# Scores in pairs on two row strips, further strips, and another order of GpSimd's low parts

## What was changed

The scores of the first attention are made for two heads at a time, their products alternating between two strips of 32 rows, and head h+1's scores no longer start before those of head h are read if h is odd. The products for relative positions and the selections of queries and keys are cut to strips of 64 rows, the position features to strips of 32 rows, in an order that alternates strips. GpSimd splits only the up weights of expert 0 before the features; it takes three of the four pairs of features' low parts instead of two, and puts the down weights of expert 0 in three pieces between the normalisations of probabilities. Two sums with biases move to later places in its program. Some `keep_warm` products are taken away and others are added. The diff, cut:

```diff
         LAST_BANK = 1
+        PIECE = 2 * CH
+        FIRST_W2 = HT * CH // PIECE
...
-                    sp.wait_ge(S["w2_loP"], e - 1)
+                    sp.wait_ge(S["w2_loP"], FIRST_W2 + e - 2)
...
-            pool.wait_ge(ld["xtok"], 16)
-            pool.wait_ge(ld["rows"], 16)
-            bproj = rows[:, R_BPROJ:R_BPROJ + CH].unsqueeze(1).broadcast_to([128, TT, CH])
-            pool.tensor_tensor(xb[:, :, :], xtok[:, :, :], bproj, ALU.add).then_inc(S["xb_done"], 1)
-
...
+            pool.wait_ge(ld["xtok"], 16)
+            pool.wait_ge(ld["rows"], 16)
+            bproj = rows[:, R_BPROJ:R_BPROJ + CH].unsqueeze(1).broadcast_to([128, TT, CH])
+            pool.tensor_tensor(xb[:, :, :], xtok[:, :, :], bproj, ALU.add).then_inc(S["xb_done"], 1)
...
-            def split_first(e):
-                zero_low(e)
-                if e == 0:
-                    pool.wait_ge(S["ln_xn"], TT)
-                split_w1(e)
-                if e == 1:
-                    pool.wait_ge(S["o1_ps"], HEADS1 // 2)
-                    pool.wait_ge(S["w1_lo"], 2 * (e + 1))
-                    pool.memset(xB_bias[REST:128, :].bitcast(fp32), 1.0).then_inc(S["ones_set"], 1)
-                    pool.wait_ge(S["ones_set"], 1)
-                pool.wait_ge(S["w2_hi"], e + 1)
-                low_part(e, W_DOWN, W_ALL, 128, "w2_loP")
-
-            split_first(0)
-            pool.wait_ge(S["x1_done"], TT)
-            bout = rows[:, R_BOUT:R_BOUT + CH].unsqueeze(1).broadcast_to([128, TT, CH])
-            pool.tensor_tensor(x1b[:, :, :], x1[:, :, :], bout, ALU.add).then_inc(S["x1b_done"], 1)
-
-            for r in range(2):
+            zero_low(0)
+            pool.wait_ge(S["ln_xn"], TT)
+            split_w1(0)
+            for r in range(3):
                 pool.wait_ge(S["rfhi_done"], r + 1)
                 h = slice(2 * r, 2 * r + 2)
                 pool.tensor_tensor(rf_lo[:, :, h, :], rfeat[:, :, h, :], rf_hi[:, :, h, :].bitcast(fp32), ALU.subtract).then_inc(S["rflo_done"], 1)
...
                 for j in range(2 if s < NB // 2 - 1 else 1):
                     b = 2 * s + j
                     pool.tensor_scalar(p1(s)[:, j, :], p1(s)[:, j, :], rrec1[:, b:b + 1], 1.0, ALU.mult, ALU.mult).then_inc(S["pn1_done"], 1)
+                if s < FIRST_W2:
+                    pool.wait_ge(S["w2_hi"], 1)
+                    low_part(0, W_DOWN + s * PIECE, W_DOWN + (s + 1) * PIECE, 128, "w2_loP")
+            pool.wait_ge(S["x1_done"], TT)
+            bout = rows[:, R_BOUT:R_BOUT + CH].unsqueeze(1).broadcast_to([128, TT, CH])
+            pool.tensor_tensor(x1b[:, :, :], x1[:, :, :], bout, ALU.add).then_inc(S["x1b_done"], 1)
             pool.wait_ge(S["score1_done"], NB // 2 + 1)
             pool.wait_ge(S["pn1_done"], NB - 1)
-            split_first(1)
+            pool.wait_ge(S["x1b_done"], 1)
+            zero_low(1)
+            split_w1(1)
+            pool.wait_ge(S["o1_ps"], HEADS1 // 2)
+            pool.wait_ge(S["w1_lo"], 4)
+            pool.memset(xB_bias[REST:128, :].bitcast(fp32), 1.0).then_inc(S["ones_set"], 1)
+            pool.wait_ge(S["ones_set"], 1)
+            pool.wait_ge(S["w2_hi"], 2)
+            low_part(1, W_DOWN, W_ALL, 128, "w2_loP")
...
-                act.wait_ge(S["u_ps"], (1, 4)[g])
+                act.wait_ge(S["u_ps"], (3, 6)[g])
...
-            for r in range(2, HEADS1 // 2):
+            for r in range(3, HEADS1 // 2):
...
             keep_warm(4, zeros[:, 0:128], zeros[:, 0:TOK], 7)
+            pe.wait_ge(ld["xT"], 16)
+            keep_warm(1, zeros[:, 0:128], zeros[:, 0:TOK], 7)
...
-            keep_warm(3, zeros[:, 0:128], zeros[:, 0:TOK], 7)
+            keep_warm(1, zeros[:, 0:128], zeros[:, 0:TOK], 7)
+            pe.wait_ge(S["gn_log"], 1)
+            keep_warm(1, zeros[:, 0:128], zeros[:, 0:TOK], 7)
...
-                q = (q0, q1v1[0:64, :])[g]
-                for it in range(TT):
-                    dst = bank[U_BANK[it]][:, 0:n] if g == 0 else bank[U_BANK[2]][:, it * TOK:it * TOK + n]
-                    mm(dst, q[:, it * 128:(it + 1) * 128], relx[g][:, :, :].rearrange("p a x -> p (a x)"), start=True, stop=True).then_inc(S["u_ps"], 1)
+                if g == 0:
+                    for n, (it, half) in enumerate(((0, 0), (1, 1), (0, 1), (1, 0))):
+                        r, heads = slice(64 * half, 64 * (half + 1)), slice(4 * half, 4 * (half + 1))
+                        if n == 2:
+                            pe.wait_ge(S["u_ps"], 2)
+                        dst = bank[U_BANK[it]][:, 0:RELTOK[0]].rearrange("p (x h) -> p x h", h=G0)[:, :, heads]
+                        last = mm(dst, q0[r, it * 128:(it + 1) * 128],
+                                  relx[0][r, :, :].rearrange("p a (x h) -> p (a x) h", h=G0)[:, :, heads], start=True, stop=True)
+                        last.then_inc(S["u_ps"], 1)
+                else:
+                    for it in range(TT):
+                        mm(bank[U_BANK[2]][:, it * TOK:it * TOK + n], q1v1[0:64, it * 128:(it + 1) * 128],
+                           relx[1][:, :, :].rearrange("p a x -> p (a x)"), start=True, stop=True).then_inc(S["u_ps"], 1)
 
 
             def select(t, src, dst, done):
-                m = src.shape[0]
+                r = slice(64 * (t % 2), 64 * (t % 2) + 64)
                 sel = K_SEL + 128 * (t % 2)
-                mm(dst, cst0[0:m, sel:sel + 128], src[:, :], start=True, stop=True).then_inc(S[done], 1)
+                mm(dst, cst0[r, sel:sel + 128], src[r, :], start=True, stop=True).then_inc(S[done], 1)
...
+            pe.wait_ge(S["u_act"], 1)
+            keep_warm(1, ident, cst0[:, 0:TOK], 6)
...
-            def score0(h):
-                t, r = h // 4, slice(32 * (h % 4), 32 * (h % 4 + 1))
+            def score_pair(p):
+                t = p // 2
                 pe.wait_ge(S["qparts_done"], t + 1)
                 pe.wait_ge(S["klo_done"], t + 1)
-                if h == 1:
+                if p == 0:
                     pe.wait_ge(S["nrm_done"], 4)
-                if h >= 2:
-                    pe.wait_ge(S["nscore_done"], TT * (h - 1))
-                for it in range(TT):
-                    q = qparts[t][r, it * 128:(it + 1) * 128]
-                    dst = halves(SCORE_BANK[h % 2], TOK)[:, it, :]
-                    mm(dst, q, khigh[t][r, :], start=True, stop=False)
-                    last = mm(dst, q, klow[t][r, :], start=False, stop=True)
-                last.then_inc(S["score_done"], 1)
+                else:
+                    pe.wait_ge(S["nscore_done"], TT * 2 * p)
+                for it in range(TT):
+                    for keys in (khigh, klow):
+                        for h in (2 * p, 2 * p + 1):
+                            r = slice(32 * (h % 4), 32 * (h % 4 + 1))
+                            last = mm(halves(SCORE_BANK[h % 2], TOK)[:, it, :], qparts[t][r, it * 128:(it + 1) * 128], keys[t][r, :],
+                                      start=(keys is khigh), stop=(keys is klow))
+                            if it == TT - 1 and keys is klow:
+                                last.then_inc(S["score_done"], 1)
...
-                if h < 3 or h % 2:
+                if h < 3 or h > 9:
...
-            pe.wait_ge(S["u_act"], 1)
-            keep_warm(2, ident, cst0[:, 0:TOK], 6)
+            keep_warm(3, ident, cst0[:, 0:TOK], 6)
             centred(4)
-            score0(0)
+            score_pair(0)
...
-                if h + 1 < HEADS0:
-                    score0(h + 1)
+                if h % 2 and h + 1 < HEADS0:
+                    score_pair((h + 1) // 2)
...
-            for h in range(HEADS1):
-                last = mm(bank[RF_BANK[h // 2]][:, (h % 2) * TOK:(h % 2 + 1) * TOK], wposx[:, h, :, :].rearrange("p i f -> p (i f)"), qpos[:, :], start=True, stop=True)
-                if h % 2:
-                    last.then_inc(S["rf_ps"], 1)
+            for odd in range(2):
+                for r in range(HEADS1 // 2):
+                    rows_of_pair = slice(32 * r, 32 * (r + 1))
+                    last = mm(bank[RF_BANK[r]][:, odd * TOK:(odd + 1) * TOK], wposx[rows_of_pair, 2 * r + odd, :, :].rearrange("p i f -> p (i f)"),
+                              qpos[rows_of_pair, :], start=True, stop=True)
+                    if odd:
+                        last.then_inc(S["rf_ps"], 1)
...
-                        pe.wait_ge(S["rflo_done"], 2)
-                        pe.wait_ge(S["rfeat_done"], HEADS1 + 2)
+                        pe.wait_ge(S["rflo_done"], 3)
+                        pe.wait_ge(S["rfeat_done"], HEADS1 + 1)
...
-            keep_warm(1, ident, cst0[:, 0:TOK], RF_BANK[0])
+            keep_warm(3, ident, cst0[:, 0:TOK], RF_BANK[0])
...
-                    pe.wait_ge(S["w2_loP"], e + 1)
+                    pe.wait_ge(S["w2_loP"], FIRST_W2 + e)
...
```

More of the change, by code:

```diff
@@ L673, in rel_products @@
                 n = RELTOK[g]
-                dve.wait_ge(S["u_ps"], (2, 4)[g])
+                dve.wait_ge(S["u_ps"], (4, 6)[g])
                 if g == 1:
```

## The program it belongs to

```python
x = x + conv_attention(group_norm(x))      # 12 heads of 16, depthwise 3x3 on q, k, v, relative positions
    # q, k, v = layer_norm(dwconv3x3(qkv)); attn = softmax(q*scale @ k.T + rel_h(q) + rel_w(q)); out = (attn @ v + q) @ w_proj.T + b
t = t + attention(layer_norm(t))           # 8 heads, key size 16, value size 24
    # content = (q/4 + rel_content_bias) @ k.T; position = relative_shift((q/4 + rel_pos_bias) @ pos_k.T)
    # pos_k[n] = central_mask_embed(n) @ Wpos : masks |n| < 2**(m+1) - 1
t = t + experts(layer_norm(t))             # 8 experts, hidden size 768, weights of the best 2 by a gate, all 8 computed
    # y_e = relu(x @ w1[e].T + b1[e]) @ w2[e].T + b2[e]; out = sum_e tok_w[:, e] * y_e
```

## Baseline

| | before |
|---|---|
| runs, median (lowest to highest) | 168.9 us (167.91 to 169.0) |
| profiled execution, its own time | 168.67 us |
| its span in the profile | 166.8 us |
| TensorE busy | 157.2 us, 94% |
| VectorE busy | 116.1 us, 70% |
| ScalarE busy | 92.1 us, 55% |
| GpSimd busy | 89.0 us, 53% |
| chain that ended last: TensorE / GpSimd | 80% / 8% |

### Its profile

How to read it: one execution, slowest core, us unless ns; L and a number is a source line. 1 busy time by engine, 2 the same in 40 slices (tenths; PEclk the granted TensorE clock), 3 DMA queues, 4 the chain that set the end, 5 groups by cost and what they waited for, 6 DMA issues and landing times.

```text
span 166.8 us, 2896 instructions
## 1 busy us (share of the span) xinstructions
PE 157.2 (94%) x995; PEld 136.0 (81%) x995; DVE 116.1 (70%) x291; ACT 92.1 (55%) x217; POOL 89.0 (53%) x113
## 2 busy tenths in 40 slices
PE   7699999999999978997999999998999999999992
PEld 5378476578787766885998897998899999999992
DVE  0638699698979846596587635385499797976752
ACT  3123607689696882590898635286256675653500
POOL 8499964578386502991556493008926448091000
PEclk9999999999999999999999999999999999999999
DMA  5950042216600000630000270026528748500001
GB/s 157 309 183 0 2 141 62 75 56 154 273 4 0 0 0 0 190 147 0 0 2 4 41 290 0 4 49 284 189 46 285 194 156 271 182 13 0 4 0 47
DMA packets 6404, 15.91 MB, mean 95 GB/s; under 512 B 1358, under 2 KB 3702, under 8 KB 6390
## 3 DMA queue, kind: packets, MB, share of 16 engines
q1 hardware_dynamic: 6102, 15.27, 28.8%
q10 hardware_dynamic: 288, 0.45, 0.8%
HBM read 14.72 MB, written 0.96 MB: 94 GB/s over the span
## 4 chain that ended last, share of the span: by engine, by line
PE 80%; POOL 8%; DMA 3%; DVE 3%; ACT 2%; issue 2%; ACTq 0%; POOLq 0%; DVEq 0%
PE bank L1310 18%; PE bank L1334 11%; PE bank L1335 5%; PE bank L1000 5%; PE bank L968 5%; PE bank L1088 4%; PE bank L1197 4%; POOL wsplit L348 4%; DMA cols<-in_cols 3%; PE bank L1061 3%; PE bank L1076 3%; PE bank L1230 2%; PE bank L1204 2%; POOL tapw L305 2%; PE bank L1024 2%; POOL wsplit L376 2%
## 5 line engine op out<-in xcount | busy, mean ns | idle before, releaser
L348 POOL TENSOR_TENSOR wsplit<-wraw,wsplit 128x768 fp32r<-128x768 f32 (+2 forms) x18 | 35.3, 1983 | 37.0 <-ACT wsplit L423 16.9
L1310 PE MATMUL bank<-xparts,wsplit 128*128 128x256 f32 x240 | 31.0, 285 | 1.0 <-issue 0.9
L1310 PEld LDWEIGHTS bank<-xparts,wsplit 128*128 128x128 f32 x240 | 29.4, 191 | 1.7 <-ACT wsplit L423 1.2
L1334 PE MATMUL bank<-wsplit,parts 128*128 128x384 f32 x96 | 27.7, 358 | 0.0
L423 ACT ACTIVATE wsplit<-wraw 128x1536 fp32r<-128x1536 f32 (+1 forms) x16 | 21.1, 1329 | 9.9 <-PE bank L1335 7.4
L335 POOL TENSOR_TENSOR attn<-relt 128x256 f32<-128x256 f32 x24 | 18.8, 807 | 11.2 <-DVE nmax L738 7.5
L1335 PE MATMUL bank<-wsplit,parts 128*128 128x192 f32 x96 | 24.0, 250 | 0.0
L597 ACT ACTIVATE parts<-bank 128x512 fp32r<-128x512 f32 x24 | 14.3, 598 | 13.6 <-PE bank L1310 13.4
L1335 PEld LDWEIGHTS bank<-wsplit,parts 128*128 128x128 f32 x96 | 18.3, 191 | 0.0
L891 DVE SCALAR_TENSOR_TENSOR parts<-bank,parts 128x512 fp32r<-128x512 f32 x24 | 15.5, 681 | 4.0 <-ACT parts L597 4.0
L1334 PEld LDWEIGHTS bank<-wsplit,parts 128*128 128x128 f32 x96 | 18.1, 188 | 0.0
(11 more groups left out here) (191 smaller groups left out, 304.4 us busy)
## 6 DMA issues: line engine op xcount, KB each, us to landing
wraw<-in_wexp SPq DMA_DIRECT2D x8, 768.0 KB, 4.7
wraw<-in_wexp SPq DMA_DIRECT2D x8, 576.0 KB, 4.8
cst<-in_cst SPq DMA_DIRECT2D x1, 544.0 KB, 7.1
rel_products<-ubuf SPq DMA_DIRECT2D x2, 248.0 KB, 2.0
wqkv<-in_wqkv SPq DMA_DIRECT2D x1, 432.0 KB, 5.5
cst<-in_cst ACTq DMA_DIRECT2D x1, 376.5 KB, 4.3
w1cat<-in_w1cat SPq DMA_DIRECT2D x1, 336.0 KB, 6.3
wqkv<-in_wp SPq DMA_DIRECT2D x3, 96.0 KB
```

Source lines behind the costliest of these rows:

```text
L348: pool.tensor_tensor(w[:, 1, a:b], wraw[0:p, e % 2, a:b], w[:, 0, a:b].bitcast(fp32), ALU.subtract).then_inc(S[done], 1)
L1310: last = mm(halves(UP_BANK[u % 4], TOK)[:, i, :], wt, x[:, :], start=(n == 0), stop=(n == len(terms) - 1))
L1334: mm(y, h_hi[:, e % 2, hh, t], w[:, :, c], start=(hh == 0), stop=False)
```

## A guess before measuring

Two stages were taken to bound the kernel: the first attention, with TensorE fullest but only VectorE's waits to gain, and the second attention's start. 2.7 + 1.0 + 0.3 = 4.0 us, so 168.9 becomes 164.9 us, range 162.6 to 167.2.

## Measured

New time over old: 0.9911, so faster.

| | before | after |
|---|---|---|
| runs, median (lowest to highest), 20 each | 168.75 us (167.91 to 170.54) | 168.0 us (166.44 to 171.91) |
| ratio to before, 95% interval | | 0.9911 [0.9884, 0.9938] |
| profiled execution, its own time | 168.67 us | 168.59 us |
| its span | 166.8 us | 166.8 us |
| mean granted clock of the span | 1.00 | 0.98 |

The account below looks back on a forecast made before the run.

Parts of the forecast that it names:

- Products on two strips overlap, a pair costs half: First attention: if products on two strips of rows overlap, a pair of heads costs TensorE about half its present scores.
- The first attention gains 2.7 us, as VectorE's 3.2 us of waits vanish and four missing fillers give 1.6 us: First attention: shorter TensorE work saves VectorE's 3.2 us score waits, less new short waits per pair; 2.7 us taken.
- The second attention's first score comes 1.0 us earlier: 0.8 by GpSimd's order, 0.2 by features on strips: Second attention: GpSimd, free at about 69.2, starts the score about 0.8 us earlier, 1.0 with features on four strips.
- Relative products and selections on strips give 0.3 us: Relative products and selections on strips: worth some 0.3 us, since VectorE and two added fillers bound that stretch.
- The down weights' pieces fit between the normalisations, and the experts keep their time: Second attention and experts: three down-weight pieces, about 0.9 us each, fit between normalisations; the expert stage keeps its time.
- A lower clock where fillers are gone: Rival: lower clock loses the second attention's gain, strips don't overlap; about 171.4 us, slower by over 1% at 0.06.

## Afterwards

### Why the prediction was wrong: less came off the path, and the clock took part of it back

Measured was 0.9% faster (ratio 0.9911, interval 0.9884 to 0.9938; median 168.0 us) where 4.0 us, to 164.9 us, were predicted. The main cause is that most of the TensorE time which the strips and missing fillers save wasn't on the path: in the first attention, at full clock, TensorE's busy time fell from 30.1 to 25.3 us, and the stage became only 1.6 us shorter, where 2.7 were forecast. The second attention's first score gave 0.5 us instead of 1.0, and the relative products and selections 0.1 at most instead of 0.3, so that at full clock the whole change is worth 2.1 to 2.2 us. The second cause is a lower granted clock: in the profiled execution two stretches at 1.2 GHz gave back 0.44 and 1.64 us, which made its span 166.8 us, the same as before. Of the changed kernel's twenty executions seven had a mean clock of 0.999 or 1.0 and took 166.44 to 167.12 us, and thirteen had 0.957 to 0.99; of 28 executions of the kernel before for which the clock is on record, none was under 0.996, while every variant of the changed kernel run beside those had some executions at 0.99 or less. That the change brings the low clock is shown by that; that it does so through TensorE's new waits is likely and not shown.

- *Products on two strips overlap, a pair costs half.* Right. Eight products take 0.74 us where four took 0.73. The Trainium skill, TensorEngine Tiling (Array Packing), section Theoretical Speedup, gives up to 4 times for a contraction of at most 32 rows; the features on four strips take 1.15 us instead of 3.62, some 3 times, which agrees with that as an upper bound.
- *The first attention gains 2.7 us, as VectorE's 3.2 us of waits vanish and four missing fillers give 1.6 us.* This step failed. With scores by single heads and all the fillers put back, the stretch from the first score product to the last output products took 31.24 us; with pairs and full clock it took 29.62: 1.62 us. Leaving aside the wait for head 0's scores, which is longer (1.1 instead of 0.4 us) but ends as long after the first product as before, VectorE's waits for scores fell by 2.4 us, from 3.2 to 0.8, in the two views below. But 0.8 us of new waiting came: for ScalarE's high parts (0.4 instead of 0.2), for GpSimd's bias (0.4) and for the last head's values (1.7 instead of 1.5). The forecast had allowed 0.5 us for waits left and waits new together; it was 1.6. The fillers gave nothing beside the pairs: with those of heads 3, 5, 7 and 9 put back and head 10's gone, the same stretch took 29.61 us. Their count was off as well, since the change takes four fillers away and adds one, three in net.

VectorE's waits, 31 to 62 us before, and 31 to 61 us in the changed kernel with fillers in both of TensorE's 1.25 us waits, so that the clock held (who waited, for whom, total, times, longest):

```profile
DVE attn L738 <- PE bank L1062: 3.6, 6, 1.4
DVE lnw L726 <- PE bank L1088: 1.5, 1, 1.5
DVE parts L708 <- ACT parts L481: 0.2, 1, 0.2
```

```profile
DVE attn L739 <- PE bank L1078: 1.9, 4, 1.1
DVE lnw L727 <- PE bank L1108: 1.7, 1, 1.7
DVE parts L709 <- ACT parts L482: 0.4, 2, 0.3
DVE attn L739 <- POOL attn L332: 0.4, 1, 0.4
```

- *The second attention's first score comes 1.0 us earlier: 0.8 by GpSimd's order, 0.2 by features on strips.* This step failed in both terms. With GpSimd's old order put back alone the first score came at 75.11 instead of 74.47 us, so the order is worth 0.64 us. Before, VectorE's two low parts ended at 76.12 us and GpSimd's at 75.57, so by these ends the first score at 76.23 waited for VectorE, though its row names GpSimd; and in the new order GpSimd waited for ScalarE's high parts. The strips for the features cost 0.16 us instead of giving 0.2: with the features' products over all 128 rows the stretch to the first score took 13.55 us against 13.71. VectorE's masks and ScalarE's high parts set the low parts' time, not TensorE's products.
- *Relative products and selections on strips give 0.3 us.* The first score product stood at 30.70 instead of 30.79 us. That is no shown gain, as it stood at 30.70 to 31.09 us in profiles of kernels with the same code up to there.
- *The down weights' pieces fit between the normalisations, and the experts keep their time.* Right: from the second attention's first score to the experts it took 27.71 us at full clock against 27.67 before, and the rest 62.9 to 63.0 in both.
- *A lower clock where fillers are gone* stood only in the sentence on the other side, together with strips that don't overlap. The low clock came although the strips do overlap. After 1.25 us of idle time at 72 to 73.4 us the granted clock went to 1.2 GHz for 3.4 us and the score steps took twice as long; in the profile of a kernel with three fillers more in that wait the clock held there, the stretch to the experts was 27.71 instead of 29.35 us and the span 165.2 instead of 166.8. The Trainium skill, TensorE: Matmul & The Clock Gate, section Part 1: The HAM clock gate, says that the gate goes by how busy TensorE has lately been, with the states 1.2 and 2.4 GHz, and that its observation doesn't start with the kernel. The traces agree on the two levels; and one kernel's executions here had mean clocks from 0.957 to 1.0, which fits the second statement. With the features over 128 rows TensorE was busy through the same wait, and the clock stayed as well.

How firmly do the waits and the low clock belong together? In the profiles of the changed kernel and its six variants a wait of 1.24 or 1.25 us stood seven times in one of the two places (ending at about 49.8 us in the first attention or at 73.4 to 74.6 us in the second), and a low stretch followed five of them. The two without one are a kernel with single heads' scores, in the second attention, and the kernel with features over 128 rows, in the first. Where the wait was absent, filled or 0.85 us at most, no low stretch followed in nine cases, the kernel before included. But fillers didn't make low stretches rare over all executions: of sixteen executions with fillers in one or both waits ten still had mean clocks of 0.97 to 0.99, beside thirteen of twenty of the changed kernel. Where low stretches lie in executions without a profile isn't recorded. So that a wait makes a low stretch likelier fits the profiles, and what else brings one stays open.

The clock isn't all that moves the times either. In one group of 21 executions the kernel before took 168.51 to 170.72 us at mean clocks of 0.997 to 1.0, and no profile shows why. Differences of 1% between the ratios of kernels measured at different times, as 0.9911 for the changed kernel and 0.9842 with both waits filled, can't be put down to the clock by these runs.

### What to carry to other kernels

Before counting a saving on the fullest engine, find out which engine releases the next step and count only its waits; then add the waits that the new dependencies make. Three fillers more in a 30 us stage, 1.3 us of work that didn't move it by 0.02 us, show in one run that the engine isn't the bound there. When work comes off TensorE ahead of a stage that it does bound, look whether it now stands idle, and whether its clock falls behind the wait. The slower form of the work can be the better one: features over all 128 rows kept TensorE busy and brought the first score 0.16 us sooner, and three executions of four took 166.3 to 166.4 us.

### What the runs showed of the hardware

- The same low stretch of 3.4 us costs what the stage makes of it: 1.64 us in the second attention, where TensorE is the bound, 0.44 us in the first, where it had time to spare (30.06 against 29.62 us).
- In a program whose TensorE was busy for 92% of the span, an idle time of 1.25 us was followed, some 2.3 us after its end, by 3.4 us at 1.2 GHz in the profile of the changed kernel. With GpSimd's old order TensorE idled twice there, for 1.24 and 1.00 us, and 6.8 us at 1.2 GHz followed. In the four profiles with that wait filled or worked through, none followed it. The same code with the same wait of 1.25 us in the first attention had a low stretch in three profiles and none in a fourth.
- Products on different strips of 32 rows start together and cost nothing extra in fp32r (0.74 us for eight, 0.73 for four); four strips of features ran 3 times as fast (1.15 against 3.62 us), and the score that waits for them came no sooner.
- VectorE's subtraction of a pair of features' low parts (128x512) took very different times. With GpSimd at the same kind of work beside it, it took 1.43 and 1.75 us in the kernel before, 2.44 us with the old order put back and 0.82 us in the changed kernel; with GpSimd already done, 0.68 us (the second one of the old order). GpSimd's own took 1.26 us ahead of VectorE's in the changed kernel and 2.93 us for the two beside it.
